# Scaling half of the softmax rows on POOL instead of DVE in the feed-forward attention

**Profiler page.** One profiled execution on the slowest core, in us unless ns is written; L12 is line 12 of the kernel. 1 busy time (PEld: TensorE's weight loads), 2 busy tenths in 40 slices (PEclk: granted clock), 3 DMA queues, 4 the chain that ended last, 5 costly groups with the idle time before them and its releaser, 6 DMA issues.

```text
span 144.0 us, 3097 instructions; the slowest of 8 cores (140.7 to 144.0 us)
## 1 busy us (share of the span) xinstructions
PE 129.9 (90%) x1175; PEld 94.6 (66%) x1175; DVE 91.4 (64%) x209; ACT 72.8 (51%) x182; POOL 73.7 (51%) x72
## 2 busy tenths in 40 slices
PE   6694999999999998899999999898999798899980
PEld 1533866998888766666557756473746466599980
DVE  1097199999968691368669767466399984143132
ACT  4027337865775365535551550400779884274650
POOL 2037332699999799869879689924000000120001
PEclk9999699999999999999999999999999999999999
DMA  4999999100000189960000000000000000000000
GB/s 112 153 287 292 347 301 322 68 7 2 0 0 0 15 250 305 330 278 1 5 2 5 0 5 0 0 5 0 0 2 0 5 0 2 5 0 0 0 0 18
DMA packets 4926, 11.24 MB, mean 78 GB/s; under 512 B 808, under 2 KB 1584, under 8 KB 4912
## 3 DMA queue, kind: packets, MB, share of 16 engines
q1 hardware_dynamic: 4768, 11.04, 25.2%
q10 hardware_dynamic: 144, 0.01, 0.1%
HBM read 10.98 MB, written 0.07 MB: 77 GB/s over the span
## 4 chain that ended last, share of the span: by engine, by line
PE 51%; DVE 16%; issue 13%; POOL 7%; DMA 7%; SPq 2%; ACT 2%; POOLq 0%; DVEq 0%; ACTq 0%
PE PS L542 7%; DMA arena_a<-in_a_wvo 7%; PE PS L584 6%; PE PS L486 4%; PE PS L597 3%; PE PS L452 3%; POOL kT L1158 3%; POOL kT L1156 3%; DVE xrd L1002 2%; PE PS L657 2%; PE PS L91 2%; DVE arena_x L998 2%; PE PS L92 2%; PE PS L93 2%; PE PS L419 2%
## 5 line engine op out<-in xcount | busy, mean ns | idle before, releaser
L844 ACT ACTIVATE arena_x<-PS 128x1024 f32<-128x1024 f32 x16 | 15.5, 1022 | 17.2 <-PE PS L542 17.2
L998 DVE TENSOR_SCALAR arena_x<-arena_x 128x1024 f32<-128x1024 f32 x16 | 15.6, 997 | 10.7 <-ACT arena_x L844 10.7
L1171 POOL TENSOR_TENSOR arena_a<-arena_a 128x512 f32<-128x512 f32 x8 | 10.2, 1279 | 16.8 <-DVE arena_a L954 16.8
L542 PE MATMUL PS<-qS,kT 32*128 32x256 f32 x256 | 16.1, 387 | 1.4 <-POOL kT L1158 1.0
L584 PE MATMUL PS<-arena_x,xv 128*32 128x256 f32 x256 | 15.4, 381 | 0.4 <-DVE arena_x L998 0.4
L542 PEld LDWEIGHTS PS<-qS,kT 32*128 32x128 f32 x256 | 12.6, 184 | 4.8 <-issue 2.6
L98 PE MATMUL PS<-idle 128*128 128x512 bf16 x41 | 12.0, 438 | 1.3 <-POOL idle L1161 1.3
L584 PEld LDWEIGHTS PS<-arena_x,xv 128*32 128x32 f32 x256 | 8.0, 110 | 6.6 <-DVE arena_x L998 1.5
L452 PE MATMUL PS<-xT,arena_a 128*128 128x256 f32 x32 | 10.7, 475 | 1.3 <-DMA arena_a<-in_a_w 1.2
L1206 POOL TENSOR_TENSOR xs<-arena_x 128x512 f32<-128x512 f32 x8 | 11.3, 1442 | 0.6 <-DVE arena_x L998 0.6
L905 ACT ACTIVATE k_t<-PS,arena_a 128x128 f32<-128x128 f32 x32 | 9.1, 366 | 5.0 <-PE PS L715 5.0
(11 more groups left out here) (181 smaller groups left out, 296.6 us busy)
## 6 DMA issues: line engine op xcount, KB each, us to landing
arena_a<-in_experts SPq DMA_DIRECT2D x8, 514.0 KB, 9.2
arena_a<-in_a_w SPq DMA_DIRECT2D x4, 256.0 KB, 8.0
arena_x<-in_x_w SPq DMA_DIRECT2D x4, 256.0 KB, 9.8
arena_a<-in_a_wvo SPq DMA_DIRECT2D x2, 512.0 KB, 9.9
xwq<-in_x_w SPq DMA_DIRECT2D x1, 512.0 KB
x_wo<-in_x_wo SPq DMA_DIRECT2D x1, 512.0 KB
f_wqk<-in_f_wqk SPq DMA_DIRECT2D x1, 512.0 KB
arena_a<-in_a_rope SPq DMA_DIRECT2D x1, 256.0 KB, 5.7
```

What stands on the lines that cost most here:

```text
L542: last = pe.matmul(PS[:, SB + i, c * S:(c + 1) * S], kT[r, n, part, ks], qS[r, n % 2, part * S:(part + 1) * S], start=(part == 0), stop=(p ...
L844: act.activation(xp[:, s % 2, 2 * m:2 * m + 2, :, :].rearrange("p i c n -> p (i c n)"), PS[:, SB + 2 * m:SB + 2 * m + 2, :].rearrange("p a ...
L998: dve.tensor_scalar(p, p, CLIP_LO, CLIP_HI, ALU.max, ALU.min).then_inc(x_clip, 1)
L1171: pool.tensor_tensor(rot[:, k % 2, 0, :], rot[:, k % 2, 0, :], rot[:, k % 2, 1, :], ALU.add)\
```

**Timings so far.**

| what | value |
|---|---|
| time, median of 3 runs | 144.24 us (144.03 to 144.45) |
| the profiled execution, its own time | 145.74 us |
| span of its slowest core (core 4) | 144.0 us; all cores 140.7 to 144.0 |
| busy share of the span: PE, DVE, ACT, POOL | 90%, 64%, 51%, 51% |
| chain that ended last, by engine | PE 51%, DVE 16%, issue 13%, POOL 7%, DMA 7% |
| granted TensorE clock, core 4 | 0.986 of full speed |

**Reference program.**

```python
def _causal_attention(nx, Wqkv, bqkv, Wo, bo):
    ...
    scores = jnp.einsum('bqhd,bkhd->bhqk', q, k) / jnp.sqrt(jnp.float32(HEAD_DIM))
    scores = jnp.where(causal, scores, jnp.finfo(scores.dtype).min)
    attn = jax.nn.softmax(scores, axis=-1)
    out = jnp.einsum('bhqk,bkhd->bqhd', attn, v).reshape(B, S, D)
    return out @ Wo + bo
```

**Change tried.** The second pair of each group is scaled on POOL, by one multiplication of the whole pair (128x512) with the reciprocals broadcast along the keys. DVE still takes the reciprocal and scales the first pair in two instructions. The transposes wait for one semaphore a pair, `g_prob` from DVE or `g_probp` from POOL.

```diff
@@ -265,8 +265,8 @@
         "x_Q x_qT x_S x_exp x_clip x_s2 x_s1 x_O x_D x_rd x_on x_Y")
     f_wq, f_qb, f_lb, f_T, f_act, f_QK, f_V, f_hid, f_std, f_zero, f_vsb, m2_x2b = sems(
         "f_wq f_qb f_lb f_T f_act f_QK f_V f_hid f_std f_zero f_vsb m2_x2b")
-    g_S, g_max, g_exp, g_rd, g_prob, g_PT, g_pTa, g_pTv, g_O, g_oT, g_Y = sems(
-        "g_S g_max g_exp g_rd g_prob g_PT g_pTa g_pTv g_O g_oT g_Y")
+    g_S, g_max, g_exp, g_rd, g_prob, g_probp, g_PT, g_pTa, g_pTv, g_O, g_oT, g_Y = sems(
+        "g_S g_max g_exp g_rd g_prob g_probp g_PT g_pTa g_pTv g_O g_oT g_Y")
     d_x3, d_res, d_T, d_nT, d_G, d_gl, d_top, d_ti, d_tf, d_w, d_e, d_one, d_g, d_gT, d_gTs, d_B = sems(
         "d_x3 d_res d_T d_nT d_G d_gl d_top d_ti d_tf d_w d_e d_one d_g d_gT d_gTs d_B")
     e_H, e_gelu, e_Y, e_acc = sems("e_H e_gelu e_Y e_acc")
@@ -652,7 +652,7 @@
 
                 wait(pe, (g_pTa, g_pTv)[p], g)
                 pe.wait_ge(f_std, p + 1)
-                pe.wait_ge(g_prob, 2 * g + p + 1)
+                pe.wait_ge((g_prob, g_probp)[p], g + 1)
                 for j in range(4):
                     last = pe.transpose(PS[:, PT + p, j * P:(j + 1) * P],
                                         fs[:, g % 2, 2 * p + j // 2, (j % 2) * P:(j % 2 + 1) * P], ident)
@@ -1051,8 +1051,10 @@
                 hs = slice(2 * p, 2 * p + 2)
                 dve.wait_ge(g_exp, 4 * g + 2 * p + 2)
                 dve.reciprocal(frd[:, g % 2, hs], fden[:, g % 2, hs]).then_inc(g_rd, 1)
-                dve.wait_ge(g_rd, 2 * g + p + 1)
-                for hh in (2 * p, 2 * p + 1):
+                if p == 1:
+                    return
+                dve.wait_ge(g_rd, 2 * g + 1)
+                for hh in (0, 1):
                     last = dve.tensor_scalar(fs[:, g % 2, hh, :], fs[:, g % 2, hh, :],
                                              frd[:, g % 2, hh:hh + 1], None, ALU.mult)
                 last.then_inc(g_prob, 1)
@@ -1231,6 +1233,11 @@
 
             pool.wait_ge(ln_2.first, 1)
             pool.tensor_tensor(resid[:, 0, :], x2[:, 0, :], rows[:, 1, :], ALU.add).then_inc(m2_x2b, 1)
+            for g in range(FG):
+                pool.wait_ge(g_rd, 2 * g + 2)
+                pool.tensor_tensor(fs[:, g % 2, 2:4, :], fs[:, g % 2, 2:4, :],
+                                   frd[:, g % 2, 2:4].unsqueeze(2).to_broadcast([P, 2, S]), ALU.mult)\
+                    .then_inc(g_probp, 1)
             ln_rstd(pool, ln_3)
 
             pool.wait_ge(d_w, 1)
```

**Predicted.** The prediction took a loop of waits through DVE's and TensorE's in-order queues as the bound. POOL's longer pass adds 0.8 + 0 + 0.9 = 1.7 us, so 144.24 + 1.7 = 145.9 us, range 145.0 to 146.9; slower 0.85.

**After the run.** Change in run time: +1.5%.

| what | before | after |
|---|---|---|
| time, first measurement | 144.25 us (4 runs, 144.03 to 144.45) | 146.81 us (4 runs) |
| ratio | | 1.015, interval 1.0094 to 1.0206 |
| time, second measurement | 144.10 us (17 runs) | 145.43 us (13 runs) |
| ratio | | 1.008, interval 1.0032 to 1.0127 |
| profiled execution, slowest core | 144.0 us, others 140.7 to 142.9 | 144.3 us, others 141.9 to 142.7 |

The change makes the kernel slower, by 1.5% in the first measurement and 0.8% in the second. The times are medians of all runs. Left out of the ratios are runs in which one die (half of the cores) had a clearly lower clock or which took over 1.5% longer than the fastest of their kernel. What the change costs is read best inside one execution, between two instructions that stand on either side of it.

What follows compares the result with a forecast made beforehand.

Steps and rivals of the forecast that it cites:

- The loop through two in-order queues: About 104 to 121 us: DVE's maximum, reciprocal and scaling, TensorE's transposes, next scores, maximum again; POOL's pass takes scaling's place.
- DVE's freed time has no use: In the loop, 0.63 us of scaling leaves DVE per group, unused because its next maximum needs scores behind the transposes.
- a gain conceivable: If DVE's fill is the limit and TensorE's waits have slack, 0.6 us is won: 143.6 us; faster given 0.07.
- The length of the pass: POOL's 128x512 scaling pass: 1.4 us plus about 0.1 hand-over, against 0.63 us of scaling on DVE.
- the prediction's own sum: First group 1.4 + 0.1 - 0.63, some 0.8 us; second about 0; last two a further 0.9; together 1.7 us later.
- rival of a pass slowed by DVE: POOL's pass slowed by DVE's traffic to 1.6 us or more makes 146.9 us; no chance of its own given.
- 0.8 + 0 + 0.9: Delays in us: first group's scores, maximum and stack 0.8; second group's transposes about 0; last transposes a further 0.9.
- The value sums: Second group: its late transposes lie beside the stack and value sums, which the next scores await anyway; cost about 0.
- Why the tail is late: Last two groups: DVE's copy awaits the third's transposes, last reciprocal follows, then 1.4 us of POOL; a further 0.9 us.

**Why the prediction was right in direction and too large in its sum.**

The prediction was slower, 145.9 us against 144.24. The kernel did get slower: by a ratio of 1.015 in the first measurement and 1.008 (1.0032 to 1.0127) in a second one with more runs. The main cause: TensorE's transposes of the second pair of heads of each group wait for the scaled pair, in program order ahead of the next scores, and POOL's way to it is 0.47 us longer than DVE's. That way is exposed twice, for the first and the last group. From its first activation to the one behind it the attention went from 23.36 to 24.30 us on every core, and putting only the first and last group on POOL gave the same 24.30 us.

1. **The loop through two in-order queues: right.** The prediction had DVE's maximum, reciprocal and scaling, then TensorE's transposes and next scores, then again the maximum as one loop. After the change POOL's pass stands in it where DVE's scaling stood, and TensorE waits for POOL four times, 1.8 us in all.

2. **DVE's freed time has no use: right.** DVE was busy 2.92 of 3.00 us at its fullest, which made a gain conceivable. After the change it idles 0.66, 0.85 and 0.80 us ahead of three of its maxima, each time for scores that come no earlier than before (the first at the same time, the other two 0.46 and 0.47 us later). DVE was full, but what it did there was itself a step of the loop.

3. **The length of the pass: mis-sized.** The prediction took 1.4 us, from other POOL passes of 1.28 to 1.44 us over 128x512, and 0.1 us for the hand-over, against 0.63 us on DVE: 0.8 to 0.9 a pass. The pass takes 1.04 us. Reciprocal to transposes went from 0.95 us (107.93 to 108.88) to 1.42 us (107.38 to 108.80), so 0.47: 0.42 for the pass and 0.05 for the hand-over. With 1.04 us in place of 1.4 the prediction's own sum gives 2 x (1.04 + 0.1 - 0.63) = 1.02 us, close to the 0.94 measured. The passes that the estimate was drawn from read two full operands; this one reads a full one and a broadcast of two numbers a row. With a full tile in place of the broadcast the pass took 1.27 us and the attention 24.8 us, so the form of the operand is the reason. GPSIMD Engine Reference of the Trainium skill, section 3.1, says that the two inputs of a POOL pass take turns at one read port, which sets the pace of a two-input pass at about 2.6 cycles an element, and it has no other figure for a broadcast input. An estimate from that figure, at the section's 1.2 GHz, is 1.11 us for 512 elements: the pass with two full operands lies above it (1.27 us), the broadcast one below it (1.04 us), so here the rule doesn't cover the broadcast, and no run shows the port itself.

   The prediction's rival of a pass slowed by DVE, 1.6 us or more, did not come: the pass took 1.04 us in the change, and still 1.04 us when an idle pass was put beside DVE's scalings. Its 146.9 us would by the prediction's own sum have taken a pass of about 1.9 us.

4. **Which passes are exposed: right for the kernel as changed.** Predicted 0.8 + 0 + 0.9, measured 0.46 + 0 + 0.48. The second group's late transposes lie beside the stack (DVE's writing of the fourth group's queries and keys), which the next scores wait for: TensorE's idle time there shrank from 0.82 to 0.35 us. The value sums, which the prediction named too, are not what these scores wait for. The third group's are not free by themselves: with only the two middle groups on POOL the attention took 23.65 us, 0.29 more than before, as TensorE is busy 2.62 of the 2.66 us from there to the last transposes. In the change the last pass covers that.

5. **Why the tail is late: wrong in its story.** The prediction had DVE's copy of the third group's second half wait for its transposes. In the trace the copy (116.80) follows straight on DVE's scaling (116.27, 0.62 us long) with no wait for TensorE; copy and last reciprocal are late by the first group's delay alone (0.47 us), and the last pass adds its own 0.47:

```profile
116.27 0.62 DVE L1058 TENSOR_SCALAR arena_x<-arena_x,frd 128x256 f32<-128x256 f32 x2
116.80 0.69 DVE L1090 COPY arena_x<-PS 128x512 f32<-128x512 f32 x1
117.40 0.16 DVE L1053 RECIPROCAL frd<-fden 128x2 f32<-128x2 f32 x1
```

6. **The total: near by luck.** 1.7 us was forecast, and 0.94 us is what the attention shows on each core and what the median core shows over many executions (141.13 to 142.07 us). The first measurement's 2.2 us (1.5% of 144.25) holds about 1.2 more. The second measurement excludes a ratio of 1.015 and includes 1 + 0.94 / 144 = 1.0065. The time is that of the slowest of eight cores, and in the first measurement's three runs that core stood 2.1 to 2.4 us above the median core, against 1.0 to 1.3 us on average in the second. In the one of the three with a trace, the slowest core began the attention at 99.94 us and the others at 97.47 to 98.23, so it was late ahead of the change; in the kernel before it was likewise late, 100.48 against 97.25 to 99.38. That the extra is such a draw fits these numbers. It isn't proved: the other two have no trace, and their median cores too, at 142.75 and 142.8 us, stand some 0.7 above the second measurement's.

**What to carry to other kernels.**

An engine that is nearly full need not be what bounds the stage: if its instruction is one step of a loop of waits, moving it to an idle but slower engine lengthens the loop by the difference, and the relieved engine waits. Count a pass only where nothing later covers its delay, and take its length from a pass with the same kinds of operands. Where an effect is under 1% and the time is that of the slowest of eight cores, measure between two instructions on each core: here that agreed to 0.02 us on eight cores whose whole spans ran from 140.7 to 144.0 us.

**What the runs showed of the hardware.**

- A POOL pass that starts beside DVE's scaling from SBUF to SBUF holds it up: with an idle pass of 1.04 us put beside them, two scalings took 1.50 us instead of 0.62, while the pass kept its 1.04 us. DVE's maxima, which read PSUM, kept 0.69 us beside a pass in the changed kernel. The Trainium skill, SBUF — State Buffer, section "SBUF: two separate sides", says that a POOL instruction and a DVE instruction in a two-port mode, or with two SBUF inputs, take a shared pair of ports as an exclusive lock for a whole instruction, and that whichever starts first gets it. This trace agrees on the lock (1.50 against 0.62 us) and not on the order: the first scaling started 0.04 us ahead of the pass (105.82 against 105.86), and it was the one held, for 1.23 us in place of 0.35, while the pass was not. No run here shows DVE's mode.
- A broadcast operand makes POOL's multiplication of 128x512 shorter, 1.04 against 1.27 us.
- With that idle pass TensorE's granted clock fell in the attention on five of the eight cores, and their attention took 26.66 to 28.47 us, against 26.36 to 26.37 on the three that kept it. On core 1 it was 0.50 of 2.4 GHz, the 1.2 GHz level, from 108 to 116 us, after a stretch with TensorE busy 2.68 of 4.00 us, and the attention took 28.47 us; core 0, busy 2.67 of 4.00 us in that stretch, kept full clock and took 26.37. The first of the two fences is core 1's windows, the second core 0's:

```profile
104.00:108.00 4.00, 2.68 (x19) 1.67 (x17) 3.69 (x9) 3.30 (x14) 1.04 (x1) 0.90 0.00 0
108.00:112.00 4.00, 4.00 (x18) 2.92 (x16) 3.23 (x7) 2.43 (x9) 1.04 (x1) 0.50 0.00 0
```

```profile
104.00:108.00 4.00, 2.67 (x19) 1.64 (x18) 3.91 (x10) 3.30 (x14) 1.04 (x1) 1.00 0.01 2
108.00:112.00 4.00, 2.86 (x21) 1.88 (x19) 3.92 (x9) 3.30 (x12) 1.04 (x1) 1.00 0.00 0
```

The changed kernel kept its full clock there, 1.00 on all eight cores from 98 to 123 us.
